# Expert weights of a mixture-of-experts tail split once and kept, on one core: gate and value parts made per expert, GpSimd freed of weights

### What does this kernel compute?

```python
logits = xf @ gate_w + expert_bias                 # 1024 x 8
probs = softmax(logits)
rw, sel = top_k(probs, 2)
rw = rw / (rw.sum(-1, keepdims=True) + 1e-8)
combine = zeros((N, 8)).at[arange(N)[:, None], sel].add(rw)
for e in range(8):                                 # w_gate, w_value: 256 x 512, w_out: 512 x 256
    hidden = silu(xf @ w_gate[e]) * (xf @ w_value[e])
    out = out + combine[:, e:e + 1] * (hidden @ w_out[e])
t = t + out                                        # xf is the layer-normed t
```

### Which lines change?

- The gate and value weights are split once for each expert. The high parts go into a new tensor `high`, which lies over buffers that are out of use by then; the low parts are written over the weights themselves. Sixteen halves (an expert's gate or value weights, 128 x 1024) are split: the first eight by ScalarE between pieces of the attention block and by VectorE there and in the routing, the other eight in the first tile steps.
- The first eight tiles are the first 128 rows of each expert, in the fixed order `ORDER`; the table covers only the remaining 15 tiles (`NX`), so the first gathers and the first steps of the engines wait for no table.
- The down weights are still split for each tile; their low part moves from GpSimd to VectorE. GpSimd does no weight work.
- The layer norm's last reciprocal deviation on GpSimd (`inv_std`, batch 3) goes ahead of the scatters instead of between them, and VectorE uses it ahead of the second router group.
- The late loads of the value and down weights of experts 6 and 7 are issued behind the scatters and the first four gathers.
- The matmuls on zeros that run ahead of the tiles grow from 8 to 24 and wait for the counts instead of the table and the weights.
- To make room, buffers are moved, and the selection matrices of the conv block are stored in zero-padded form for 128 partitions instead of 64 (a load of 27 x 128 columns for 18 x 128; its matmuls contract over 128 rows).

```diff
+ORDER = (2, 4, 5, 3, 0, 1, 6, 7)
+NX = NTILE - NE
...
+        high = nc.alloc_sbuf_tensor_at("high", [P, NE * 2 * CT * FE], F32R, offset=zone_at)
+        wg_low = nc.alloc_sbuf_tensor_at("wg_low", [P, NE * CT * FE], F32R, offset=wg_at)
+        wv_low = nc.alloc_sbuf_tensor_at("wv_low", [P, NE * CT * FE], F32R, offset=wv_at)
...
+        HALVES_AHEAD = 8
+        def halves_of(s):
+            return (HALVES_AHEAD + s,) if s < NE - 2 else (2 * NE - 2, 2 * NE - 1) if s == NE - 2 else ()
+        def landed_at(j):
+            return 16 * (j // NSLOT + 1)
...
-            sp.wait_ge(S["ctx_mm"], B)
-            for e in range(NEARLY, NE):
-                load_expert(wv_all, w_value, e, CT, "ld_exp")
-            sp.wait_ge(S["lg_mm"], B)
-            for e in range(NEARLY, NE):
-                load_expert(wo_all, w_out, e, FT, "ld_exp")
...
-            sp.wait_ge(S["table"], 1)
-            def load_rows(j, slot_):
-                row = sp.value_load(tile_row[0:1, bass.ds(j, 1)], min_val=0, max_val=EMPTY)
+            def load_rows(j, slot_, row):
                 wait_buffer(sp, "xg_mm", j - NSLOT + 1)
                 wait_buffer(sp, "yo_ev", j - NSLOT + 1)
                 wait_buffer(sp, "ids_set", j - NSLOT + 1)
-                sp.dma_start(xg[:, slot_, :], routed[bass.ds(row, P), :]).then_inc(S[f"gx{slot_}"], 16)
+                sp.dma_start(xg[:, slot_, :], routed[row, :]).then_inc(S[f"gx{slot_}"], 16)
+            def load_first(j):
+                load_rows(j, j % NSLOT, slice(ORDER[j] * REGION, ORDER[j] * REGION + P))
+            def load_more(j, slot_):
+                row = sp.value_load(tile_row[0:1, bass.ds(j - NE, 1)], min_val=0, max_val=EMPTY)
+                load_rows(j, slot_, bass.ds(row, P))
 
             sp.wait_ge(S["pad_st"], 16 * (NE + 1))
             sp.wait_ge(S["scat_done"], 16 * TT * TOPK)
-            for u in range(NSLOT):
-                load_rows(u, u)
+            for j in range(NSLOT):
+                load_first(j)
+            for e in range(NEARLY, NE):
+                load_expert(wv_all, w_value, e, CT, "ld_up2")
+            for e in range(NEARLY, NE):
+                load_expert(wo_all, w_out, e, FT, "ld_dn2")
+            for j in range(NSLOT, NE):
+                load_first(j)
+            sp.wait_ge(S["table"], 1)
+            for j in range(NE, FIRST + 1):
+                load_more(j, j % NSLOT)
             with sp.Fori(0, LOOPS) as i:
                 for u in range(NSLOT):
-                    load_rows(NSLOT * i + NSLOT + u, u)
+                    load_more(NSLOT * i + FIRST + 1 + u, (FIRST + 1 + u) % NSLOT)
...
-            for b in range(B - 1):
+            for b in range(B):
                 inv_std("ln2", Q_LN2 + b * TB, TB, b + 1)
-            for i in range(2):
-                scatter(i)
-            inv_std("ln2", Q_LN2 + 3 * TB, TB, 4)
-            for i in range(2, TT):
+            for i in range(TT):
                 scatter(i)
...
-            def down_low(j):
-                e = pool.value_load(tile_e[0:1, bass.ds(j, 1)], min_val=0, max_val=NE - 1)
-                pool.wait_ge(S["wo_hi"], j + 1)
-                pool.tensor_tensor(wo_r[:, 1, :], wo_all[:, bass.ds(e * (FT * C), FT * C)], wo_r[:, 0, :].bitcast(F32),
-                                   ALU.subtract).then_inc(S["wo_lo"], 1)
-            def gate_low_end(j):
-                e = pool.value_load(tile_e[0:1, bass.ds(j, 1)], min_val=0, max_val=NE - 1)
-                pool.wait_ge(S["wg_hi"], j + 1)
-                pool.tensor_tensor(wg_r[:, 1, WG_DVE:CT * FE], wg_all[:, bass.ds(e * (CT * FE) + WG_DVE, CT * FE - WG_DVE)],
-                                   wg_r[:, 0, WG_DVE:CT * FE].bitcast(F32), ALU.subtract).then_inc(S["wg_lo_end"], 1)
             def row_numbers(j, odd, slot_, landed):
                 pool.wait_ge(S[f"gx{slot_}"], landed)
 
...
                 pool.tensor_copy(ids[:, odd:odd + 1], xg[:, slot_, C:C + 1].bitcast(U32)).then_inc(S["ids_set"], 1)
 
             def step(s, odd, slot_, landed):
-                gate_low_end(s + 1)
                 if not isinstance(s, int) or s >= 2:
                     add(s - 2, odd)
                 row_numbers(s - 1, 1 - odd, slot_, landed)
-                down_low(s)
-            pool.wait_ge(S["table"], 1)
-            gate_low_end(0)
-            gate_low_end(1)
-            down_low(0)
...
-            def up(j, x_low, w, w_hi, w_lo, bank, slot_, done):
+            def expert_of(j):
+                if isinstance(j, int) and j < NE:
+                    return ORDER[j]
+                return pe.value_load(tile_e[0:1, bass.ds(j - NE, 1)], min_val=0, max_val=NE - 1)
+            def up(j, e, which, bank, slot_, done):
                 o = pb[bank + slot_][:]
+                low = (wg_low, wv_low)[which]
+                def w_high(k):
+                    return high[:, bass.ds(e * (2 * CT * FE) + (which * CT + k) * FE, FE)]
                 pe.wait_ge(S["xg_hi"], j + 1)
-                pe.wait_ge(S[w_hi], j + 1)
+                if isinstance(j, int) and j < NE:
+                    pe.wait_ge(S["up_hi"], 2 * j + which + 1)
                 for k in range(CT):
-                    pe.matmul(o, xgT[:, slot_, 0, k * P:(k + 1) * P], w[:, 0, k * FE:(k + 1) * FE], start=(k == 0), stop=False)
-                if x_low:
+                    pe.matmul(o, xgT[:, slot_, 0, k * P:(k + 1) * P], w_high(k), start=(k == 0), stop=False)
+                if which == 0:
                     pe.wait_ge(S["xg_lo"], j + 1)
                 for k in range(CT):
-                    pe.matmul(o, xgT[:, slot_, 1, k * P:(k + 1) * P], w[:, 0, k * FE:(k + 1) * FE], start=False, stop=False)
-                pe.wait_ge(S[w_lo], j + 1)
-                if w is wg_r:
-                    pe.wait_ge(S["wg_lo_end"], j + 1)
+                    pe.matmul(o, xgT[:, slot_, 1, k * P:(k + 1) * P], w_high(k), start=False, stop=False)
+                if isinstance(j, int) and j < NE:
+                    pe.wait_ge(S["up_lo"], 2 * j + which + 1)
                 for k in range(CT):
-                    last = pe.matmul(o, xgT[:, slot_, 0, k * P:(k + 1) * P], w[:, 1, k * FE:(k + 1) * FE], start=False, stop=(k == CT - 1))
+                    last = pe.matmul(o, xgT[:, slot_, 0, k * P:(k + 1) * P], low[:, bass.ds(e * (CT * FE) + k * FE, FE)],
+                                     start=False, stop=(k == CT - 1))
                 last.then_inc(S[done], 1)
...
+                e = expert_of(s)
                 wait_buffer(pe, "silu", s - 1)
-                up(s, True, wg_r, "wg_hi", "wg_lo", 1, odd, "g_mm")
+                up(s, e, 0, 1, odd, "g_mm")
                 hidden_transposed(s - 1, 1 - odd)
                 rows_in(s + 1, rows_slot, landed)
 
                 wait_buffer(pe, "h_set", s - 1)
-                up(s, False, wv_r, "wv_hi", "wv_lo", 3, odd, "u_mm")
+                up(s, e, 1, 3, odd, "u_mm")
                 down(s - 1, 1 - odd)
 
-            pe.wait_ge(S["ld_exp"], 16 * 3 * NE)
-            pe.wait_ge(S["table"], 1)
-            keep_clock(8, 7)
-            rows_in(0, 0, 16)
-            up(0, True, wg_r, "wg_hi", "wg_lo", 1, 0, "g_mm")
-            up(0, False, wv_r, "wv_hi", "wv_lo", 3, 0, "u_mm")
-            rows_in(1, 1, 16)
+            pe.wait_ge(S["pad_row_set"], 1)
+            keep_clock(24, 7)
+            rows_in(0, 0, landed_at(0))
+            up(0, ORDER[0], 0, 1, 0, "g_mm")
+            up(0, ORDER[0], 1, 3, 0, "u_mm")
+            rows_in(1, 1, landed_at(1))
...
+            def up_high(n):
+                e, which = ORDER[n // 2], n % 2
+                if n == 0:
+                    act.wait_ge(S["ld_up"], 16 * (NE + NEARLY))
+                if n == 2:
+                    act.wait_ge(S["fold_mm"], 1)
+                if n == 8:
+                    act.wait_ge(S["ctx_mm"], B)
+                if n == 12:
+                    act.wait_ge(S["t2_st"], 16 * (B + 1))
+                if n == 13:
+                    act.wait_ge(S["ld_up2"], 16 * (NE - NEARLY))
+                if n == 14:
+                    act.wait_ge(S["scat_done"], 16 * TT * TOPK)
+                at = (2 * e + which) * CT * FE
+                act.activation(high[:, at:at + CT * FE], (wg_all, wv_all)[which][:, e * CT * FE:(e + 1) * CT * FE],
+                               ACT.Copy).then_inc(S["up_hi"], 1)
             folded_high(wqk_r[:, 0], 2, "qk_mm", "qk_hi")
             relu2(1)
             folded_high(wvo_r[:, 0, :, 0:C], 3, "vo_mm", "vo_hi")
             relu3(0)
+            up_high(0)
+            up_high(1)
             tokens(0)
...
+            up_high(2)
             queries(0)
             relu3(1)
             channel_major(1, 1)
+            up_high(3)
...
+            up_high(4)
             weights_transposed(1)
+            up_high(5)
...
+            up_high(6)
             softmax(3)
             normalise(2, 2)
             weights_transposed(3)
             router_exp(0)
+            up_high(7)
...
```

(139 more changed lines are left out.)

44 lines of the change are left out of this document (20 added, 24 removed).

### What did one profiled run look like?

How to read it: one execution, slowest core, us unless ns; L and a number is a source line. 1 busy time by engine, 2 the same in 40 slices (tenths; PEclk the granted TensorE clock), 3 DMA queues, 4 the chain that set the end, 5 groups by cost and what they waited for, 6 DMA issues and landing times.

```text
span 312.6 us, 5441 instructions
## 1 busy us (share of the span) xinstructions
PE 255.1 (82%) x1410; PEld 198.7 (64%) x1410; DVE 220.2 (70%) x503; ACT 175.3 (56%) x284; POOL 170.8 (55%) x147
## 2 busy tenths in 40 slices
PE   7877899999876899834283899999999999999940
PEld 5656455554666899723262687777787777878730
DVE  0487866778757777863740488898988889888840
ACT  0176677642335565502220788778787887878810
POOL 3202633240202001027740489999999999999982
PEclk9997899999985999975556899999999999999965
DMA  7799900000650002053892003324233242422322
GB/s 217 218 364 387 363 4 2 0 0 2 212 192 0 2 0 69 34 172 134 247 187 71 0 18 41 64 34 65 37 47 56 34 68 34 56 47 38 47 20 31
DMA packets 23937, 28.25 MB, mean 90 GB/s; under 512 B 4080, under 2 KB 18928, under 8 KB 23792
## 3 DMA queue, kind: packets, MB, share of 16 engines
q1 hardware_dynamic: 16880, 20.26, 20.4%
q0 software_dynamic: 4224, 6.37, 12.2%
q10 hardware_dynamic: 2816, 1.43, 2.0%
HBM read 20.46 MB, written 7.59 MB: 90 GB/s over the span
## 4 chain that ended last, share of the span: by engine, by line
PE 31%; DMA 28%; POOL 12%; DVE 10%; issue 8%; ACT 6%; POOLq 4%; ACTq 0%; SPq 0%; DVEq 0%
DMA out<-early,ids 24%; PE bank L607 5%; PE bank L709 4%; POOL parts L458 4%; POOL routed L420 3%; PE bank L593 3%; POOL parts L465 3%; DMA routed<-xrow,slot 2%; POOLq L456 2%; PE bank L514 2%; PE bank L550 2%; PE bank L569 2%; PE bank L529 2%; PE bank L803 2%; PE bank L581 1%
## 5 line engine op out<-in xcount | busy, mean ns | idle before, releaser
L458 POOL TENSOR_TENSOR parts<-wo_all,parts 128x1024 fp32r<-128x1024 f32 x23 | 57.6, 2506 | 1.9 <-ACT parts L1169 1.9
L451 POOL DMA_INDIRECT out<-early,ids x23 | 47.4, 2062 | 6.9 <-issue 4.1
L1634 DVE TENSOR_TENSOR parts<-wg_all,parts 128x768 fp32r<-128x768 f32 x24 | 38.4, 1601 | 11.9 <-ACT parts L1169 8.2
L404 POOL TENSOR_TENSOR rstd<-var_e,neg_half 128x2 f32<-128x2 f32 (+2 forms) x13 | 9.8, 759 | 60.1 <-DVE var_e L1400 38.1
L411 POOL TENSOR_TENSOR parts<-wv_all,parts 64x512 fp32r<-64x512 f32 x12 | 16.2, 1347 | 32.4 <-DVE parts L1289 22.4
L897 PE MATMUL bank<-parts 128*128 128x512 f32 x92 | 32.0, 430 | 0.9 <-ACT parts L1175 0.9
L1169 ACT ACTIVATE parts<-wo_all 128x1024 fp32r x23 | 24.4, 1060 | 14.4 <-PE bank L930 14.4
L906 PE MATMUL bank<-parts 128*128 128x512 f32 x92 | 30.8, 416 | 0.0
L1169 ACT ACTIVATE parts<-wg_all 128x1024 fp32r x24 | 25.5, 1062 | 8.7 <-issue 8.4
L901 PE MATMUL bank<-parts 128*128 128x512 f32 x92 | 29.4, 402 | 0.4 <-DVE parts L1639 0.4
L1634 DVE TENSOR_TENSOR parts<-wv_all,parts 128x1024 fp32r<-128x1024 f32 x24 | 29.5, 1230 | 0.0
(11 more groups left out here) (188 smaller groups left out, 574.9 us busy)
## 6 DMA issues: line engine op xcount, KB each, us to landing
wg_all<-in_w_gate SPq DMA_DIRECT2D x8, 512.0 KB, 9.3
wv_all<-in_w_value SPq DMA_DIRECT2D x8, 512.0 KB, 12.2
wo_all<-in_w_out SPq DMA_DIRECT2D x8, 512.0 KB, 6.9
early<-routed SPq DMA_DIRECT2D x24, 132.5 KB, 2.6
parts<-in_sel POOLq DMA_DIRECT2D x1, 1152.0 KB, 6.2
x_sb<-in_x SPq DMA_DIRECT2D x4, 256.0 KB, 4.5
out<-t_tok SPq DMA_DIRECT2D x4, 256.0 KB, 2.1
routed<-pad_rows SPq DMA_DIRECT2D x5, 132.5 KB, 4.7
```

Of the source, the lines that this page charges most:

```text
L451: pool.indirect_dma_start(out, bass.IndirectOffsetOnAxis(ap=ids[:, slot_:slot_ + 1], axis=0), y_moe[:, slot_, :], None, compute_op=ALU.add ...
L458: pool.tensor_tensor(wo_r[:, 1, :], wo_all[:, bass.ds(e * (FT * C), FT * C)], wo_r[:, 0, :].bitcast(F32), ALU.subtract).then_inc(S["wo_lo" ...
L1634: dve.tensor_tensor(w[:, 1, 0:n], w_all[:, bass.ds(e * (CT * FE), n)], w[:, 0, 0:n].bitcast(F32), ALU.subtract).then_inc(S[done], 1)
```

### What were the times without the change?

| | us |
|---|---|
| median of 3 runs (lowest, highest) | 312.99 (310.92, 316.36) |
| the profiled execution: its own time | 314.38 |
| its span | 312.6 |
| PE busy / share of span | 255.1 / 82% |
| PE weight load | 198.7 / 64% |
| DVE | 220.2 / 70% |
| ACT | 175.3 / 56% |
| POOL | 170.8 / 55% |

### What was expected?

The prediction took GpSimd's own work and the adds' transfers to pace the old tile loop, and TensorE the new one. Gains of 11.4 + 5 + 5 - 2 = 19.4 us take 313 to about 293 us, range 286 to 302.

### What happened to the run time?

New time over old: 0.949, so faster.

The changed kernel takes 296.95 us, the median of 4 runs (294.26 to 299.11), against 314.68 us (310.92 to 318.43) for the kernel before: a ratio of 0.949, with a 95% interval of 0.935 to 0.963. That is 17.7 us less where 19.4 was forecast. The profiled execution took 294.26 us, with a span of 292.4. Some executions of a kernel lie 1.5% or more above its fastest; the ratios leave them out, and where such a one was profiled, with VectorE making all splits and with less work for TensorE, the text takes from it only the pace inside the tile loop.

A forecast was written before the change was run, and what follows sets the result against it.

The forecast's parts named there:

- The forecast for the loop: Tile loop: adds every 4.95 us instead of 5.47; over 22 periods 109 us for 120.3, a gain of 11.4.
- What the prediction added up for the old pace: Tile loop before: GpSimd's own work per tile, 2.5 + 0.85 us of splitting and 2.1 to issue an add, together 5.45.
- second reason: Tile loop before: the add's transfer lands 4.4 us after its issue, and the next add waits for it.
- 4.9 us for TensorE and 4.65 for the adds: Changed tile loop: TensorE's matmuls and transposes set the pace at 4.9 us; the serial adds need 4.4 plus about 0.25 wake-up.
- The first missed term: Routing ahead of the loop: last scatter's landing gains 3.7 us, early rstd and fixed addresses about 1.3; 5 in all.
- The reason given for the slow landing: Routing: the last scatter took 7.4 us to land among weight loads, which now come after it; 3.7 expected.
- The second missed term: Ahead of the first add: down projection ends near 181.3, first add starts at 186.6 with GpSimd still splitting; about 5 us gained.
- The terms for stalls: Costs: 1 us for splits added in the attention stage, mostly in idle stretches, and 1 us for stalls in the first tiles.
- The chance for slower: Chance 0.02: splits delay attention and routing's serial chain and scatters by 8 us, adds still pace at 5.6; ends near 320.

### Why was the prediction right, and where two of its terms missed?

**The cause of the gain.** The kernel was paced by GpSimd's own work. For every tile it split the down weights, split a quarter of the gate weights, issued an add and copied the row numbers, one behind the other: 2.37, 0.96, 1.56 and 0.64 us from start to start, together the 5.53 us that lie between most adds (5.47 on average). The change took the splits away and the adds start every 4.96 us, which is 11.1 of the 20.2 us by which the span fell; the first add starts 9.0 us earlier, which is the rest. The forecast for the loop was 4.95 us and 11.4. The run that shows the cause gave GpSimd its old amount of weight work back with everything else as changed: VectorE was busy for only 19.2 of 46 us, and yet the adds started every 5.44 us, and the kernel took 0.979 of the time before instead of 0.949. In part, 3.3 of 46 us, that pace is GpSimd waiting for ScalarE's high part of the down weights, which it did not do in the kernel before.

**What the prediction added up for the old pace.** It summed two splits and an add issue of 2.1 us to 5.45, and left out the copy of the row numbers, 0.76 us. The sum came near because the recorded 2.1 us of the issue run on for 0.55 us under that copy; the two cancel by luck. It also named the landing of the add as a second reason. That one did not bind: in the loop an add lands about 4.3 us after its start and the next is issued 1.1 to 1.2 us after that, and only one of 23 waited for the one before it.

**Why both halves of the change are needed.** With the kernel before changed only so that VectorE makes GpSimd's splits, and nothing kept, the time was 310.73 us (0.976 of the 317.13 beside it) and the pace 5.30 us, with VectorE busy for all of a 46 us stretch. Keeping the gate and value splits empties VectorE, to 31.14 of 46 us, and only then is TensorE the limit. The prediction gave these roles rightly: TensorE is busy for 45.72 of 46 us after.

**TensorE sets the new pace, and the adds have no slack beside it.** The prediction had 4.9 us for TensorE and 4.65 for the adds. In the changed kernel TensorE's down projections start 4.86 or 4.87 us apart in 17 of 22 cases and 4.92 on average. With three of TensorE's matmuls per tile left out (0.70 us, by their durations) the adds started every 4.60 us over the last 13 gaps, where they had started every 4.93; so TensorE was the limit, and the chain of adds is the next one, 0.3 us below. The 4.65 was near by two misses that cancel: it took 4.4 to landing and 0.25 until the next issue, and the run shows 3.8 and 0.76.

In the changed kernel's trace, however, 21 of 23 adds wait for the one before to land, and from the eighth add on the scaled result lies ready 1.0 to 2.8 us before its add starts. What keeps the adds from catching up is the length of their issue (VectorE's down-weight split and the add, twice):

```profile
207.08 1.23 DVE L1698 TENSOR_TENSOR parts<-wo_all,parts 128x1024 fp32r<-128x1024 f32 x1 [0.57 <-ACT parts L1227]
207.34 2.41 POOL L486 DMA_INDIRECT out<-tiles,ids  x1 [3.14 <-DVE tiles L1727]
...
226.76 1.23 DVE L1698 TENSOR_TENSOR parts<-wo_all,parts 128x1024 fp32r<-128x1024 f32 x1 [0.59 <-ACT parts L1227]
227.84 1.58 POOL L486 DMA_INDIRECT out<-tiles,ids  x1 [2.78 <-DMA out<-tiles,ids]
```

The issue that starts with 0.97 us of the split left takes 2.41 us, the one with 0.15 us left takes 1.58, and the three that start while no such split runs take 1.56. All 20 that start inside a split are longer by what is left of it, less about 0.1 us. The split follows TensorE's down projection, so an add that catches up meets it earlier and is held for longer. That is read from this trace; no run tests it alone. In the run with less work for TensorE the issues took 1.56 us from the seventh add on, and the landings 3.8.

**The first missed term: routing.** The prediction took 3.7 us for a faster landing of the last scatter and 1.3 for the early rstd (the layer norm's last reciprocal deviation) and fixed addresses, 5 in all. The stretch from the first scatter to TensorE's first row transpose fell by only 1.5 us, from 30.6 to 29.1. The landing gained more than forecast, 7.42 to 2.48 us. What was left out is that the splits moved into this stage would hold GpSimd: five of them run back to back on VectorE, and the scatter issue that begins beside them lasts 5.85 us instead of 0.96. With those five splits taken off VectorE, and the writes of empty rows at the same place, no issue was held, the scatters took 19.6 us instead of 24.4, and the kernel took 0.921 of the time before (beside it, the changed kernel with only its late loads put back took 0.939). The prediction charged the added splits 1 us and looked at VectorE's idle time for it; the price was on another engine.

The Trainium skill, in SBUF — State Buffer, says under "Who interferes with whom" that a VectorE instruction with two SBUF inputs contends with a GpSimd instruction that reads SBUF, and under "Summary: rules for kernel authors" that the second of the two to issue fully blocks until the first finishes. The trace agrees in part: a scatter issue that starts beside a single split lasted 1.30 us (0.96 without), but the one beside five in a row lasted until the fifth was done, not the first. The first of these sections also infers that such two-input instructions do not stall the generation of descriptors. These issues were held for all that; whether it was their reading of the row numbers from SBUF or the descriptors that waited, no run here separates.

**The reason given for the slow landing did not hold.** The late weight loads were blamed. With those loads put back at their old place and all else as changed, the last scatter still landed in 2.57 us; with only the rstd put back among the scatters it landed in 2.56. The long landing, 7.4 and 7.1 us, is seen only in the two kernels that have both the early loads and the late rstd. In these the last scatter is issued within 0.3 us of the last writes of empty rows, and in the kernel before it lands together with the last of them, at 165.4 us, while the loads had landed by 157.66, before it was issued. In every other run those writes had landed before the last scatter was issued. So the writes of empty rows are the nearer suspect, and the early rstd, which brings them forward, the move that most likely cured it; a run that moves these writes alone was not made, and the cause stays open. Nor does any run separate what the fixed addresses of the first tiles gave.

**The second missed term: from the end of the first down projection to the first add.** The prediction gave 5 us for GpSimd still splitting then. The wait from that projection's end to the first add went from 5.3 us (181.3 to 186.6) to 1.8 (175.8 to 177.6), a gain of 3.5, since what follows the projection, the scaling on VectorE and the wake-up of GpSimd, stays. Against that, a term was left out: TensorE's first tile itself got 1.3 us shorter (12.5 to 11.2 us from its first transpose to the end of its first down projection), and the chain of the kernel before runs through weight splits there (ScalarE at 173.44, VectorE at 174.63), the chain after through none.

**The terms for stalls.** One us was charged for the first tiles; the first eight gaps between adds average 5.05 us and the later ones 4.92, which is 1.0. One us was charged for the splits added to attention. The stretch up to the first scatter took 138.2 us before and 135.6, 137.5, 137.8, 138.1 and 139.7 in the changed kernel and four of its variants with nearly the same work there, so no cost shows above the scatter between executions; nor can the 2.6 us of the one profiled execution be called a gain. Without it the stages give 11.1 + 1.5 + 4.9 + 0.1 = 17.6 us, where the prediction summed to 19.4.

**The other side.** The chance for slower rested on delays of 8 us ahead of the loop and a pace of 5.6. A delay of that kind did come, 4.8 us, but the old pace did not stay, so the time kept well clear of it.

### What carries over to other kernels?

When an engine is relieved of work, sum up the next engine too, by the spacing of starts and not by durations: in the kernel before with all splits on VectorE, its seven instructions of a tile add up to 5.97 us and take 5.32. Work moved into "idle" time of VectorE is not free where GpSimd issues indirect DMAs beside it; with the five splits kept out of such a stage it was 4.8 us shorter. A serial chain of DMA adds has a floor of its own, here 4.6 us per add, and it is worth knowing how near it lies before the next engine is made faster. And a variant clears a suspect only if it leaves the suspect where it was: the run that put the last rstd back among the scatters also moved the last scatter away from the writes of empty rows, and so could not test them.

### What was not expected of the hardware?

- A scatter issue on GpSimd that started beside one fp32 subtract of 128 x 1024 on VectorE took 1.30 us instead of 0.96; beside five back to back it took 5.85 and went on only when the fifth was done. The subtracts themselves took 1.20 to 1.22 us each.
- The add's issue took 1.56 us when no down-weight split was running on VectorE as it began, and up to 2.41 us when one was, longer by about what was left of it. In the kernel before it took 2.1. The landing, counted from the start of the issue, went from 4.4 us (issue 2.1) to 3.8 (issue 1.56).
- Where VectorE's 128 x 1024 splits follow one another without a wait, each begins some 0.1 us before the recorded end of the one before it; over a fully busy VectorE the durations add up to a tenth more than the time.
